# Lane one-hots and chunk numbers of a placing stage moved from SBUF to PSUM

**Trace summary.** The page is one execution under the profiler, slowest core; times in us unless marked ns, Lnnn a source line. Parts: engine busy times, 40 slices in busy tenths (PEclk is TensorE's granted clock), DMA queues, the critical chain, the costliest instruction groups (busy, mean ns, idle before and its releaser), DMA issues. The chain is left out here.

```text
span 4142.7 us, 62541 instructions
## 1 busy us (share of the span) xinstructions
PE 2971.9 (72%) x11557; PEld 1935.1 (47%) x11603; DVE 2977.0 (72%) x6088; ACT 2092.9 (51%) x4688; POOL 2320.8 (56%) x2219
## 2 busy tenths in 40 slices
PE   4887804556567477877754677776089999999798
PEld 3776703334344355656533444444044444444456
DVE  8977804555554599999867777777768888888445
ACT  3797802333331355566502666664117777777321
POOL 3888876777766566666502777774005555555100
PEclk9998956777778799999987777777599999999899
DMA  3002002333331666666612444444135666666500
GB/s 134 5 8 45 19 7 88 103 103 104 103 60 64 183 192 196 199 187 198 164 42 82 121 121 124 122 121 72 42 120 168 176 176 176 176 176 176 143 0 31
DMA packets 286136, 468.36 MB, mean 113 GB/s; under 512 B 103065, under 2 KB 191487, under 8 KB 285929
## 3 DMA queue, kind: packets, MB, share of 16 engines
q0 software_dynamic: 127360, 355.00, 30.7%
q1 hardware_dynamic: 153605, 101.78, 9.1%
q10 hardware_dynamic: 5102, 10.84, 0.7%
HBM read 425.87 MB, written 41.87 MB: 113 GB/s over the span
## 5 line engine op out<-in xcount | busy, mean ns | idle before, releaser
L2061 POOL DMA_INDIRECT x_nodes<-dst_table,m_idx x440 | 416.6, 947 | 586.4 <-ACT m_idx L2069 286.3
L1307 POOL DMA_INDIRECT l_gathered<-xl_table,l_idx x448 | 468.9, 1047 | 337.7 <-ACT l_idx L1319 192.0
L1781 PE MATMUL l_ps_sums<-l_values,l_is_lane 128*128 128x257 f32 x880 | 328.4, 538 | 359.9 <-ACT l_values L1757 359.8
L1307 POOL DMA_INDIRECT l_gathered<-value_key_table,l_idx x448 | 449.9, 1004 | 240.5 <-issue 130.5
L372 POOL DMA_INDIRECT rec_b<-attr_rows,pos_i x312 | 453.7, 1454 | 158.1 <-issue 158.1
L1174 POOL DMA_INDIRECT l_gathered<-h_table,l_idx x440 | 417.3, 948 | 151.4 <-issue 114.0
L2163 PE MATMUL m_ps_sums<-x_nodes 128*128 128x512 f32 x880 | 467.2, 613 | 8.6 <-ACT x_nodes L2092 3.2
L1781 PEld LDWEIGHTS l_ps_sums<-l_values,l_is_lane 128*128 128x128 f32 x880 | 224.4, 267 | 463.8 <-issue 335.7
L552 PE MATMUL ps_place<-place_chunks,place_lanes 128*128 128x440 f32 x1664 | 366.1, 377 | 89.4 <-DVE place_lanes L609 45.2
L1443 PE MATMUL l_ps_sums<-l_values,l_is_lane 128*128 128x272 f32 x896 | 353.4, 534 | 103.9 <-DVE sums L1578 50.4
L2150 PE MATMUL m_ps_hidden<-src_parts,m_lane_is 128*128 x880 | 418.3, 557 | 4.9 <-issue 3.6
(11 more groups left out here) (334 smaller groups left out, 6064.8 us busy)
## 6 DMA issues: line engine op xcount, KB each, us to landing
l_lane_row<-lane_rows_a SPq DMA_DIRECT2D x224, 128.0 KB, 3.3
m_lane_row<-lane_rows SPq DMA_DIRECT2D x88, 160.0 KB, 4.0
l_gathered<-value_key_table,l_idx POOLq DMA_INDIRECT x448, 4.0
l_gathered<-xl_table,l_idx POOLq DMA_INDIRECT x448, 2.8
l_gathered<-h_table,l_idx POOLq DMA_INDIRECT x440, 2.7
x_nodes<-dst_table,m_idx POOLq DMA_INDIRECT x440, 3.8
value_key_table<-p_slots SPq DMA_DIRECT2D x26, 256.0 KB, 2.0
x_nodes<-x_table SPq DMA_DIRECT2D x2, 3328.0 KB, 12.4
```

What stands on the lines that cost most here:

```text
L1307: pool.indirect_dma_start(gathered[:, c, j, :], None, table, bass.IndirectOffsetOnAxis(idx[:, c, j:j + 1], 0))\
L1781: nc.tensor.matmul(ps_sums[:, G * u + j, 0:width], is_lane[:, u, j, :], values[:, u, j, :], start=True, stop=True).then_inc(s_sums, 1)
L2061: pool.indirect_dma_start(gathered[:, c, :], None, table, bass.IndirectOffsetOnAxis(idx[:, u, j:j + 1], 0))\
```

**Starting point.**

- median time: 4147.97 us
- profiled execution: 4144.75 us, span 4142.7 us
- granted TensorE clock, mean: 0.859
- busy: TensorE, VectorE, ScalarE, GpSimd: 72%, 72%, 51%, 56%
- lane comparison, 128x512, in the loop: 682 ns, x93 between 100 and 500 us
- lane product, 128x2048: 2287 ns, x92
- chunk comparison on VectorE, 128x440: 467 ns, x46
- ScalarE's chunk instructions, a turn: seven of 650 ns, one of 1674, one of 1308

**Task.**

```python
edge_index = jnp.stack([src, dst])
edge_index_t = jnp.stack([src, dst], axis=1)
h = jnp.maximum(_layernorm(x, axis=-1), 0.0)
x = x + _L0_gnn_ref(h, src, dst, edge_weight, L0_gnn_W, L0_gnn_bias)
h = jnp.maximum(_layernorm(x, axis=-1), 0.0)
x = x + _L1_gnn_ref(h, edge_index_t, edge_weight1, ...)
h = jnp.maximum(_layernorm(x, axis=-1), 0.0)
x = x + _L2_gnn_ref(h, edge_index, ...)
h = jnp.maximum(_layernorm(x, axis=-1), 0.0)
x = x + _L3_gnn_ref(h, edge_index, edge_attr_16, ...)

def _L0_gnn_ref(seq, edge_row, edge_col, edge_vals, W, bias):
    seq_fts = jnp.einsum('ni,oi->no', seq, W)
    messages = edge_vals[:, None] * seq_fts[edge_col]
    out = jax.ops.segment_sum(messages, edge_row, num_segments=N_NODES)
    return jax.nn.relu(out + bias)
```

**Change tried.** The two SBUF buffers of lane one-hots become one buffer in PSUM, so that each comparison waits for the product before it. The numbers 0 to 439 are copied once into a PSUM bank, from which both comparisons on VectorE read them. To make room, the totals and the tile numbers share a bank, and the first half of the turned order uses the bank of the turned weights.

```diff
--- before.py
+++ after.py
@@ -398,7 +398,6 @@
         def sb(name, shape, dt):
             return tmp.enter_context(nc.sbuf_tensor(name, shape, dt))
 
-        is_lane = sb("place_is_lane", [P, 2, C4, P], F32)
         lanes = sb("place_lanes", [P, 2, V, C4, P], F32R)
         places = sb("place_chunks", [P, 2, C4, NC], F32R)
         w = sb("w_raw", [P, len(turned), KC, D], F32)
@@ -433,9 +432,12 @@
         lowest = sb("lowest", [P, 2, NS], F32)
         ps_place = tmp.enter_context(nc.psum_tensor("ps_place", [P, 3, 512], F32))
         ps_w = tmp.enter_context(nc.psum_tensor("ps_w", [P, KC, KC, P], F32))
-        ps_total = tmp.enter_context(nc.psum_tensor("ps_dst_total", [P, TR], F32))
-        ps_tiles = tmp.enter_context(nc.psum_tensor("ps_tiles", [1, 512], F32))
-        ps_turn = tmp.enter_context(nc.psum_tensor("ps_order_turn", [P, 2, CQ, P], F32))
+        ps_turn_2 = tmp.enter_context(nc.psum_tensor("ps_order_turn", [P, CQ, P], F32))
+        ps_small = tmp.enter_context(nc.psum_tensor("ps_small", [P, 512], F32))
+        is_lane = tmp.enter_context(nc.psum_tensor("ps_place_is_lane", [P, C4, P], F32))
+        ps_ids = tmp.enter_context(nc.psum_tensor("ps_ids", [P, 512], F32))
+        ps_total, ps_tiles = ps_small[:, NC:NC + TR], ps_small[0:1, 0:NC]
+        ps_turn = (ps_w[:, :, :, :].rearrange("p i o q -> p (i o) q"), ps_turn_2[:, :, :])
         s_is, s_lanes, s_far, s_near, s_same, s_placed = (
             new_semaphore(f"s_place_{n}") for n in ("is", "lanes", "far", "near", "same", "placed"))
         s_done = [new_semaphore(f"s_scattered{j}") for j in range(8)]
@@ -571,7 +573,7 @@
                     turns(WEIGHTS_AT + 2 * n, WEIGHTS_AT + 2 * n + 2)
                 turns(WEIGHTS_AT + 2 * len(turned), STARTS_AT - 1)
                 pe.wait_ge(s_counts, TR // DT)
-                nc.tensor.matmul(ps_total[:, :], k.ones[0:EP, :], counts[:, :], start=True, stop=True).then_inc(s_totals, 1)
+                nc.tensor.matmul(ps_total, k.ones[0:EP, :], counts[:, :], start=True, stop=True).then_inc(s_totals, 1)
                 for n in range(2):
                     turns(STARTS_AT - 1 if n == 0 else TILES_AT + 1, TILES_AT + 1 if n == 0 else TILES_AT + 3)
                     pe.wait_ge(s_row_tiles, 1)
@@ -584,7 +586,7 @@
                 for n, rows_f in enumerate((lane_f, src_f)):
                     pe.wait_ge(s_ready, n + 1)
                     for q in range(CQ):
-                        ins = nc.tensor.transpose(ps_turn[:, n, q, 0:CR], rows_f[:, q, :], k.ident[0:CR, 0:CR])
+                        ins = nc.tensor.transpose(ps_turn[n][:, q, 0:CR], rows_f[:, q, :], k.ident[0:CR, 0:CR])
                     ins.then_inc(s_turned, 1)
                 turns(TURN_AT - 1, TURNS - 1)
                 turn(TURNS - 1, False, True)
@@ -594,10 +596,10 @@
                 step = Chain(dve, s_step)
 
                 def lanes_of(g):
-                    u, c = g % 2, C4 * g
-                    if g >= 2:
-                        dve.wait_ge(s_lanes, g - 1)
-                    nc.vector.tensor_tensor(is_lane[:, u, :, :], k.lane[:, :].unsqueeze(1).to_broadcast([P, C4, P]),
+                    c = C4 * g
+                    if g:
+                        dve.wait_ge(s_lanes, g)
+                    nc.vector.tensor_tensor(is_lane[:, :, :], ps_ids[:, 0:P].unsqueeze(1).to_broadcast([P, C4, P]),
                                             k.pos_lane[:, c:c + C4].unsqueeze(2).to_broadcast([P, C4, P]),
                                             ALU.is_equal).then_inc(s_is, 1)
 
@@ -606,7 +608,7 @@
                     if g >= 2:
                         dve.wait_ge(s_placed, g - 1)
                     dve.wait_ge(s_is, g + 1)
-                    nc.vector.tensor_tensor(lanes[:, u, :, :, :], is_lane[:, u, :, :].unsqueeze(1).to_broadcast([P, V, C4, P]),
+                    nc.vector.tensor_tensor(lanes[:, u, :, :, :], is_lane[:, :, :].unsqueeze(1).to_broadcast([P, V, C4, P]),
                                             k.values[:, :, c:c + C4].unsqueeze(3).to_broadcast([P, V, C4, P]),
                                             ALU.mult).then_inc(s_lanes, 1)
 
@@ -614,7 +616,7 @@
                     c = 2 * C4 * i + 2 * C4 - 1
                     if i:
                         dve.wait_ge(s_placed, 2 * i)
-                    nc.vector.tensor_scalar(places[:, 1, C4 - 1, :], k.chunk_ids[:, :], k.pos_chunk[:, c:c + 1], None,
+                    nc.vector.tensor_scalar(places[:, 1, C4 - 1, :], ps_ids[:, 0:NC], k.pos_chunk[:, c:c + 1], None,
                                             ALU.is_equal).then_inc(s_same, 1)
 
                 def no_rows():
@@ -671,9 +673,9 @@
 
                 def starts():
                     dve.wait_ge(s_totals, 1)
-                    totals_to_chunks(nc, step, ps_total[:, :], chunks_f[:, :], ends_a[:, :], total_i[:, :], k.zeros_t[:, :])
-
-                    step(nc.vector.scalar_tensor_tensor(spare_places[:, :], chunks_f[:, :], float(P), ps_total[:, :],
+                    totals_to_chunks(nc, step, ps_total, chunks_f[:, :], ends_a[:, :], total_i[:, :], k.zeros_t[:, :])
+
+                    step(nc.vector.scalar_tensor_tensor(spare_places[:, :], chunks_f[:, :], float(P), ps_total,
                                                         ALU.mult, ALU.subtract))
                     past_ends(row_past, ends_a)
                     step(nc.vector.tensor_reduce(row_tile[:, 0, :], row_past[:, :, :], AX_X, ALU.add))
@@ -691,7 +693,7 @@
 
                 def keep_tiles(n, tiles):
                     dve.wait_ge(s_tiles, n + 1)
-                    nc.vector.tensor_copy(tiles[:, 0:NC], ps_tiles[:, 0:NC]).then_inc(s_tiles_kept, 1)
+                    nc.vector.tensor_copy(tiles[:, 0:NC], ps_tiles).then_inc(s_tiles_kept, 1)
 
                 def lanes_by_dst():
                     dve.wait_ge(s_dst, 16 * CQ)
@@ -713,8 +715,8 @@
 
                 def keep_order():
                     dve.wait_ge(s_turned, 2)
-                    step(nc.vector.tensor_copy(k.lane_a[:, 0:NC].rearrange("p (q c) -> p q c", q=CQ), ps_turn[:, 0, :, 0:CR]))
-                    step(nc.vector.tensor_copy(k.src_at[:, 0:NC].rearrange("p (q c) -> p q c", q=CQ), ps_turn[:, 1, :, 0:CR]))
+                    step(nc.vector.tensor_copy(k.lane_a[:, 0:NC].rearrange("p (q c) -> p q c", q=CQ), ps_turn[0][:, :, 0:CR]))
+                    step(nc.vector.tensor_copy(k.src_at[:, 0:NC].rearrange("p (q c) -> p q c", q=CQ), ps_turn[1][:, :, 0:CR]))
 
                 def new_nodes():
                     dve.wait_ge(s_key_rows, 16 * H)
@@ -730,6 +732,7 @@
                 def lowest_back():
                     nc.vector.tensor_reduce(lowest[:, 1, :], k.new_node[:, :, 1:], AX_X, ALU.min).then_inc(s_lowest, 1)
 
+                step(nc.vector.tensor_copy(ps_ids[:, 0:NC], k.chunk_ids[:, :]))
                 for i in range(TURNS):
                     lanes_of(2 * i)
                     valued(2 * i)
```

**Outcome.** New time over old: 0.9677, so faster.

The kernel takes 4014.53 us, the median of four runs (4010.21 to 4017.03), against 4147.09 us before (four runs as well): a ratio of 0.9677 on record, with a 95% interval from 0.966 to 0.9693; the two medians by themselves divide to 0.968. The profiled execution took 4016.03 us, with a span of 4014.0 us.

A forecast was written before the change was run, and what follows sets the result against it. GpSimd's scatters, held up by VectorE, were taken to bound the placing stage. Ending it some 115 us earlier takes 4148 to 4033 us, given as 4036 with a little kept for remaining disturbance; range 4022 to 4065 us.

The forecast's parts named there:

- the cost of VectorE's changed turns: Placing loop: dearer chunk comparison and single-buffer waits add 0.35 us a turn, 18 us in 52 turns, counted as about 10.
- a reserve: Whole kernel: 4036 us said instead of 4033, keeping a little for disturbance that remains.
- That the stage ended on the scatters: Placing stage: products end at 519.85 us, scatters go on to 627.06, and the next stage can't start before them.
- That two SBUF operands are what disturbs: Placing loop: VectorE's product with both operands in SBUF stretches scatters; one operand in PSUM should make the stretching vanish.
- GpSimd done near 475 us: Placing stage: 312 scatters at 1.26 us, 393 us, plus some 12 us of row gathers, begun at 67 us.
- The loop's new end, put at 510 us: Placing loop: ends near 510 us instead of 519.85, without the row wait but with about 10 us of longer turns.
- VectorE's wait of 21.6 us for the gathered rows: Placing loop: VectorE's 21.6 us wait for destination rows goes, as GpSimd reaches them sooner.
- the 0.1 us that the forecast put down without a row: Placing loop: with one buffer each lane comparison waits for the product before it, some 0.1 us, twice a turn.

**Why the direction was right and the size too small.**

The forecast was 4036 us, 112 us less than before. The kernel took 4014.53 us, 132.6 us less. Two terms were wrong: the cost of VectorE's changed turns (counted as 10 us, measured as 4.0), and the way from the stage's end to the next stage, left out (5.5 us). Rounding and a reserve added to the miss.

**The main cause: GpSimd's scatters closed the placing stage, and VectorE's lane product, with both operands in SBUF, held them up.** The change cut the 312 scatters from 453.7 to 304.5 us. With only the one-hots put back into SBUF, and all else of the change kept, they took 440.4 us and the kernel 4132.83 us, so this one operand's place is worth about 118 of the 132.6 us.

**That the stage ended on the scatters: right.** Before, the loop ended at 519.85 us and the last scatter at 628.0. With enough scatters left out of the old kernel for GpSimd to finish before the loop, the next stage began 113.2 us sooner and the kernel took 4034.52 us.

**That two SBUF operands are what disturbs: right.** The Trainium skill, page "SBUF — State Buffer", section "Who interferes with whom", says that a VectorE instruction with two SBUF inputs contends with a GpSimd instruction that reads SBUF, and that one with at most one SBUF input, outside the modes that use two ports, does not. The trace agrees: a scatter issued 0.27 us into the product took 2.85 us with the one-hots in SBUF, and one issued 0.25 us into it 0.96 us with them in PSUM. The section also tells of a probe in which a tensor_tensor did not stall a DMA from GpSimd's queue; here a tensor_tensor held up an indirect scatter from that queue, and the measurement decides.

**GpSimd done near 475 us: right to 5 us.** The last scatter was issued at 479.01 us, for 627.06 before, and GpSimd then idled 26 us.

**The loop's new end, put at 510 us: 7.7 us too late.** It ended at 502.28 us, 17.6 us sooner than before. VectorE's wait of 21.6 us for the gathered rows was rightly found and is worth all of its length: put back at 21.8 us by gathering the rows later, it moved the loop's end by 21.6 us and the kernel by 20.2 us. The term that was mis-sized is the cost of the changed turns (a longer chunk comparison, and each lane comparison waiting for the product before it). It was counted as 10 us and measured as 4.0 us: the loop's end with that wait put back, 523.83, less 519.85. The other 1.7 us of the 7.7 are rounding, as 519.85 less 21.6 plus 10 is 508.3, not 510.

The pieces of a turn were about as forecast, and most of their time was absorbed. With two buffers a lane comparison that came straight after a product (73 of 104) started 0.08 us before the product's end, and with one buffer 0.03 us after it. That is 0.11 us later, for the 0.1 us that the forecast put down without a row. The chunk comparison took 0.2 us longer. Together that is 19 us (73 times 0.11 and 52 times 0.2), for 4.0 us at the loop's end. With both comparisons reading their numbers from SBUF again the loop ended 7.1 us sooner, at 495.20 us, but TensorE was busy 5.4 us less there for the same operations, so how the 4.0 us divide between the PSUM reads, the single buffer and TensorE's clock stays open.

**From the stage's end to the next stage: left out, 5.5 us.** The forecast compared the end of the last scatter with the end of the loop, as though the next stage followed both alike. Before the change, GpSimd stood idle 9.2 us between its last scatter and the next stage's first gather. From the start of the first copy behind the loop to that gather it is 3.69 us after the change. When GpSimd ends before the loop, only the 3.69 us are left. The 9.2 us (628.0 to 637.22) were in the old trace and should have been in the sum. What fills them is not shown.

The sum with both: from 628.0 (the scatters' end) to 510, 118 us, plus 7.7, plus 5.5, is 131.2 us, which is what the traces show (the first gather at 505.97 for 637.22 us). The forecast rounded its 118 us to 115 and took 3 us more off for disturbance that might remain; both made the miss larger, and disturbance of only 1 us under the products remained.

**The numbers in PSUM brought nothing.** With lane and chunk numbers read from SBUF again and only the one-hots in PSUM, the kernel took 4011.26 us, not to be told apart from 4014.53. The comparisons then disturb GpSimd, but add only 8 us of scatters, and GpSimd still stands idle 10.4 us at the stage's end.

**What to carry to other kernels.**

Where GpSimd issues indirect transfers beside VectorE, compare the duration of one transfer's issue under VectorE's long instructions with that of one alone: if it stretches to the instruction's end, move one of its two SBUF operands to PSUM, and start with the instructions that last longer than the time from one issue to the next (here 1.26 us). When a change hands the end of a stage from one engine to another, take the saving from the first instruction of the next stage, not from the last of this one. And see what else the freed engine delivered late: here its gathers of rows, worth 20 us.

**What the runs showed of the hardware that was not expected.**

An instruction with only one SBUF operand can hold a scatter up too, and another, longer one doesn't. Both stand in the timeline of the changed kernel:

```profile
384.75 2.22 DVE L727 TENSOR_SCALAR new_node<-new_node 128x3612 f32<-128x3612 f32 x1
385.44 2.36 POOL L372 DMA_INDIRECT rec_b<-attr_rows,pos_i  x1 [0.30 <-issue]
...
400.16 3.88 DVE L730 TENSOR_REDUCE lowest<-new_node 128x28 f32<-128x3584 f32 x1
400.74 0.95 POOL L372 DMA_INDIRECT rec_b<-attr_rows,pos_i  x1 [0.30 <-issue]
402.00 0.96 POOL L372 DMA_INDIRECT rec_b<-attr_rows,pos_i  x1 [0.31 <-issue]
```

The first runs through 3612 elements of a partition in 2.22 us, 0.61 ns each, and its scatter ends 0.83 us after it. The second takes 1.08 ns an element and leaves the scatters at 0.95 us. The same section of the Trainium skill says that copies, casts and tensor_scalar can, where their operands allow a fast mode, take the ports shared with GpSimd, and that tensor_reduce on this chip never contends, and the trace agrees with both. In the lane product the rate tells nothing: 1.12 ns an element with the one-hots in either memory.

The chunk comparison, a tensor_scalar as well, did the same on a small scale while it read SBUF: before the change, 16 scatters issued with 0.20 to 0.23 us of it still to run took 1.04 to 1.06 us. Moved to PSUM it takes 672 ns for 465, and no scatter under it lasts longer.

It is the scatter issued under such an instruction that waits, not the instruction. Before the change, 78 of the 104 lane products began while a scatter was running, and each took 2.28 to 2.31 us, as long as the others. The 146 scatters issued while VectorE ran nothing took at most 0.97 us, although a lane product began during 44 of them.
